# A normalisation's row statistics moved from VectorE to ScalarE and GpSimd in a gated attention block

## The diff under test

VectorE's scaling step now sums the row while it writes it (`accum_out`). GpSimd turns the sum into the negative mean and a scaled copy of it; ScalarE squares the scaled and shifted row with its own accumulator, which gives the variance. VectorE's two statistics instructions for this row are gone. The statistics of x after the addition stay on VectorE.

```diff
 def make_rstd(t, k):
     pool.wait_ge(rstd_in[k], t + 1)
-    pool.tensor_tensor(vareps[:, k:k + 1], mv[:, k, 1:2] if k else var0[:], eps_col[:], ALU.add).then_inc(rstd_eps[k], 1)
+    pool.tensor_tensor(vareps[:, k:k + 1], [var0[:], var1[:], mv[:, 2, 1:2]][k], eps_col[:], ALU.add).then_inc(rstd_eps[k], 1)
...
 def shift_mean(t, k, done):
     pool.wait_ge(rstd_done[k], t + 1)
-    pool.tensor_scalar(shifts[:, k:k + 1], mv[:, k, 0:1], rstd[:, k:k + 1], -1.0, ALU.mult,
-                       ALU.mult).then_inc(done, 1)
+    if k == 1:
+        pool.tensor_tensor(shifts[:, 1:2], amean[:], rstd[:, 1:2], ALU.mult).then_inc(done, 1)
+    else:
+        pool.tensor_scalar(shifts[:, k:k + 1], mv[:, k, 0:1], rstd[:, k:k + 1], -1.0, ALU.mult,
+                           ALU.mult).then_inc(done, 1)
+
+def attention_mean(t):
+    pool.wait_ge(o_used, t + 1)
+    pool.tensor_tensor(amean[:], asum[:], mean_col[:], ALU.mult).then_inc(amean_done, 1)
+    pool.wait_ge(amean_done, t + 1)
+    pool.tensor_tensor(amean_root[:], amean[:], root_col[:], ALU.mult).then_inc(aroot_done, 1)
...
     if live(t):                                  # GpSimd's list, after twice_silu
+        attention_mean(t)
         make_rstd(t, 1)
         shift_mean(t, 1, att_in)
         add_attention(t)
...
     scale_mid(NT - 5)
+    attention_mean(LAST)
     make_rstd(LAST, 1)
...
+def attention_variance(t):
+    act.wait_ge(aroot_done, t + 1)
+    act.activation(scratch[:], att[:], ACT.Square, scale=D ** -0.5, bias=amean_root[:],
+                   accum_out=var1[:]).then_inc(rstd_in[1], 1)
...
     if live(t):                                  # ScalarE's list
+        attention_variance(t)
         normalise_attention(t)
...
     quantise_z(NT - 5)
+    attention_variance(LAST)
...
-    dve.tensor_tensor(att[:].rearrange("p (h d) -> p h d", h=H), o_ps[:, :, 0:DH],
-                      rden[:].unsqueeze(2).to_broadcast([P, H, DH]), ALU.mult).then_inc(o_used, 1)
-    dve.wait_ge(o_used, t + 1)
-    norm_stats(att[:], 1)
+    dve.scalar_tensor_tensor(out=att[:].rearrange("p (h d) -> p h d", h=H), in0=o_ps[:, :, 0:DH], scalar=1.0,
+                             in1=rden[:].unsqueeze(2).to_broadcast([P, H, DH]), op0=ALU.mult,
+                             op1=ALU.mult, accum_out=asum[:]).then_inc(o_used, 1)

 def attention_scaled(t):                         # last tile only
-    dve.wait_ge(rstd_in[1], t + 1)
-    dve.scalar_tensor_tensor(out=att2[:], in0=att[:], scalar=mv[:, 1, 0:1], in1=gam[:],
-                             op0=ALU.subtract, op1=ALU.mult).then_inc(att2_done, 1)
+    dve.wait_ge(amean_done, t + 1)
+    dve.scalar_tensor_tensor(out=att2[:], in0=att[:], scalar=amean[:, 0:1], in1=gam[:],
+                             op0=ALU.add, op1=ALU.mult).then_inc(att2_done, 1)
```

More of the change, by code:

```diff
@@ L88, in gated_block @@
         rden = sb("rden", [P, H])
+        asum = sb("asum", [P, 1])
+        amean = sb("amean", [P, 1])
+        amean_root = sb("amean_root", [P, 1])
+        var1 = sb("var1", [P, 1])
         att = sb("att", [P, D])
@@ L239, in gated_block @@
         att2_done = sem("att2_done")
+        amean_done = sem("amean_done")
+        aroot_done = sem("aroot_done")
         att_in = sem("att_in")
```

## The computation

```python
def xattn(q, k, v, w, gamma, beta):              # 8 heads of 32
    probs = softmax(q @ k.T)                     # per head, no scaling
    probs = probs * (rank(-w) < 32)              # keep the 32 largest of w
    probs = probs / (probs.sum(-1) + 1e-5)
    out = (probs @ v)                            # 256 per row
    mu, var = out.mean(-1), out.var(-1)          # the statistics that the change moves
    return (out - mu) * rsqrt(var + 1e-5) * gamma + beta

x = x + tanh(g_xattn) * xattn(layernorm(x), ctx, ctx, fside, gamma, beta)
x = x + tanh(g_ffn) * ffn(layernorm(x))          # 8-bit rows x ternary w1, conv over rows, silu, ternary w2
```

## Where the time went without the edit

| what | value |
|---|---|
| median of 3 runs | 414.24 us (411.89 to 415.83) |
| the profiled execution's own time | 414.75 us |
| its span | 412.7 us |
| VectorE (DVE) busy | 351.3 us, 85% |
| TensorE (PE) busy | 298.7 us, 72% |
| GpSimd (POOL) busy | 279.2 us, 68% |
| ScalarE (ACT) busy | 249.3 us, 60% |
| chain that ended last, by engine | PE 31%, DVE 27%, POOL 17%, issue 9%, ACT 9% |
| mean granted TensorE clock | 0.852 of full |

### Profiler output for the unedited kernel

How to read it: one execution, slowest core, us unless ns; L and a number is a source line. 1 busy time by engine, 2 the same in 40 slices (tenths; PEclk the granted TensorE clock), 3 DMA queues, 4 the chain that set the end, 5 groups by cost and what they waited for, 6 DMA issues and landing times.

```text
span 412.7 us, 7666 instructions
## 1 busy us (share of the span) xinstructions
PE 298.7 (72%) x2060; PEld 259.2 (63%) x2060; DVE 351.3 (85%) x1737; ACT 249.3 (60%) x594; POOL 279.2 (68%) x494
## 2 busy tenths in 40 slices
PE   1365536596986978686868777788878686887974
PEld 1145335495875868485857675777668574876972
DVE  4989886879889998999899999989998999785351
ACT  3695854735547575757576756757575765552342
POOL 6265657947677878788687878786878787663111
PEclk9999955859589888988898999896988898887995
DMA  8950200202020110202020202020200200000001
GB/s 259 247 151 1 61 2 1 61 2 63 2 60 2 44 33 2 69 7 61 15 63 15 61 14 62 15 62 14 62 15 1 74 2 14 2 2 14 14 14 40
DMA packets 26682, 17.54 MB, mean 43 GB/s; under 512 B 3544, under 2 KB 26636, under 8 KB 26639
## 3 DMA queue, kind: packets, MB, share of 16 engines
q1 hardware_dynamic: 26639, 17.05, 15.2%
HBM read 14.95 MB, written 2.10 MB: 41 GB/s over the span
## 4 chain that ended last, share of the span: by engine, by line
PE 31%; DVE 27%; POOL 17%; issue 9%; ACT 9%; ACTq 0%; POOLq 0%; DVEq 0%
PE ps_a L656 12%; DVE wk L1085 11%; DVE top L1079 8%; POOL hid L407 5%; PE ps_o L681 4%; PE ps_b L711 4%; DVE negmax L1071 3%; POOL ex L399 2%; PE ps_s L588 2%; PE ps_b L603 2%; PE ps_o L620 2%; POOL rstd L376 2%; ACT ziT L890 2%; POOL keep L393 2%; PE ps_a L653 1%
## 5 line engine op out<-in xcount | busy, mean ns | idle before, releaser
L1085 DVE MATCH_REPLACE8 wk<-top,wk 128x154 f32<-128x154 f32 x384 | 111.5, 303 | 0.0
L656 PEld LDWEIGHTS ps_a<-diag,hid 128*128 128x128 f32 x720 | 102.3, 224 | 1.7 <-issue 0.2
L656 PE MATMUL ps_a<-diag,hid 128*128 128x128 f32 x720 | 101.6, 307 | 0.0
L1079 DVE MAX8 top<-wk 128x8 f32<-128x154 f32 x384 | 88.5, 303 | 0.0
L850 ACT ACTIVATE ex<-ps_s,negmax 128x154 f32<-128x154 f32 x128 | 48.1, 388 | 40.4 <-DVE negmax L1071 40.4
L407 POOL TENSOR_TENSOR hid<-hraw,dqrow 128x1024 f32<-128x1024 f32 x14 | 33.0, 2359 | 34.3 <-ACT dqrow L942 34.3
L588 PE MATMUL ps_s<-kbd,qT 128*128 128x308 f32 x128 | 45.1, 480 | 7.6 <-ACT ex L850 5.0
L603 PE MATMUL ps_b<-ident,ex 128*128 128x128 f32 x124 | 24.6, 333 | 21.7 <-ACT exT L856 21.2
L620 PEld LDWEIGHTS ps_o<-vmain,exT 128*128 128x128 f32 x256 | 38.5, 230 | 0.0
L620 PE MATMUL ps_o<-vmain,exT 128*128 128x33 f32 x256 | 37.8, 298 | 0.0
L1085 DVE MATCH_REPLACE8 wk<-top,wt 128x154 f32<-128x154 f32 x128 | 37.1, 304 | 0.0
(11 more groups left out here) (139 smaller groups left out, 656.2 us busy)
## 6 DMA issues: line engine op xcount, KB each, us to landing
wt<-in_fside_Bx8xSxS_dram SPq DMA_DIRECT2D x16, 616.0 KB, 4.4
out_dram<-res SPq DMA_DIRECT2D x16, 128.0 KB, 2.0
xs<-in_x_dram SPq DMA_DIRECT2D x1, 1792.0 KB, 9.2
hid<-in_L_ffn_w_dram SPq DMA_DIRECT2D x1, 1024.0 KB, 6.9
hid<-in_L_ffn_w_dram SPq DMA_DIRECT2D x2, 512.0 KB, 8.2
xs<-in_x_dram SPq DMA_DIRECT2D x1, 256.0 KB, 4.7
ctx_main<-in_ctx_dram SPq DMA_DIRECT2D x1, 256.0 KB
gam<-in_L_xattn_gamma_dram SPq DMA_DIRECT2D x1, 128.0 KB, 6.1
```

The source lines that it names most:

```text
L656: mm = pe.matmul(y[:, c * P:c * P + P], hid[:, c, col + k:col + k + P], diag[:, c, k], start=False, stop=(k == 2 and c == 4 * n + 3))
L1079: step(dve.max(top8[:, h], src[:, u, h]))
L1085: ins = dve.match_replace(wk[:, u, h], top8[:, h], src[:, u, h], KNOCKED)
```

## Expected

It took GpSimd's in-order work to bound most tiles and VectorE some: 12 us for 12 tiles, 0.9 us for the last, less about 4 us, gave +9 us. Forecast 423 us, 8 times in 10 between 411 and 431.

## On the chip

The edit cost 2.2% of the run time.

| what | before | after |
|---|---|---|
| median of 4 runs | 413.97 us (411.89 to 415.83) | 423.14 us (421.51 to 424.76) |
| the profiled execution's own time | 414.75 us | 421.51 us |
| its span | 412.7 us | 419.7 us |
| VectorE busy | 351.3 us | 343.1 us |
| GpSimd busy | 279.2 us | 283.5 us |

After is slower by a ratio of 1.0223, with a 95% interval of 1.0155 to 1.0291. VectorE did lose 8.2 us of work, and the kernel took 9.2 us longer by its median.

The account below looks back on a forecast made before the run.

Parts of the forecast that it names:

- the longer route: GpSimd, product to variance: two column steps, about 0.25 us each, ScalarE's square, 0.60 us, two handovers, about 0.1: 1.3 us.
- ScalarE's square with its accumulator's read: Ahead of GpSimd's variance step: GpSimd waits for it, 0.60 us from start to the end of the read.
- the cheaper shift: On GpSimd: takes 0.1 us off the 1.3 us added per tile, leaving 1.2 us.
- GpSimd's list is run strictly in order: GpSimd works in order, so masking, scales and hidden product move back too when the variance is late.
- The slack: GpSimd's spare time after the masking: about 0.2 us per tile absorbs delay, leaving 1.0 us, 12 us for 12 tiles.
- The credit for VectorE: Tiles that VectorE bounds: taking the statistics off it gives back about 4 us.
- The last tile's 0.9 us: Last tile: GpSimd's added steps cost 0.9 us, the size given where GpSimd had waited for the statistics.
- The rival: VectorE paces most tiles, GpSimd's delay fits its waits, most of 8 us returns: 408 us; faster by over 1% 0.13.

## Afterwards

### Why the prediction's total was right and two of its terms were not

The main cause: GpSimd works through its list in order, and after its 1024-wide product it now stands idle 0.71 us per tile for ScalarE's square, before it can go on to the variance, the masks and the scales of other tiles. In ten tiles from the middle of the loop these idle times come to 7.1 us, and the ten tiles took 7.1 us longer (228.29 against 221.16 us). GpSimd's own longer work there (2.8 us) was paid for the most part out of its waits for VectorE, which shrank by 2.0 us. Its wait of 2 us per tile for the hidden product's scale row took nothing up (20.3 us before, 20.1 us after), as that row and the product's other input follow from scales that GpSimd itself makes. With the square and its wait left out and GpSimd's two column steps kept, the kernel took 414.8 us. With the square kept and the mean made by VectorE, which lets the square begin about when GpSimd's product ends or earlier (0.2 us after its end in one tile, 1.2 us ahead of it in the next), it took 414.05 us. The kernel before took 413.5 us beside them, and the change 423.14 us in its own runs, where the kernel before took 413.97 us.

- The direction and its reason were right: the longer route lies on GpSimd, and it pushes masks, scales and hidden product back. From the product's start to the variance step the trace shows 3.49 us after and 2.31 us before in the tile read for the prediction, 1.18 us more (1.1 us as a mean of ten tiles), where the prediction said 1.3. ScalarE's square with its accumulator's read took 0.60 us as forecast, and the cheaper shift (0.19 against 0.26 us) gave 0.07 us back, forecast as 0.1.
- That GpSimd's list is run strictly in order carried the forecast. In the trace of after the first mask's input was released at 230.26 us, and the mask began at 233.36, behind the attention row's steps. The Trainium skill, "PSUM — Partial Sum Buffer", section "Engine vs sequencer instructions", calls the queues of ScalarE, VectorE and GpSimd strict FIFO; the trace agrees.
- The slack was mis-sized. The prediction took about 0.2 us off and charged 1.0 us per tile, 12 us for 12 tiles. Measured was 0.71 us per tile, 7.1 us for ten. The column steps alone, with the square and its wait left out, made GpSimd's route from the product to the variance 0.55 us longer and cost 0.07 us per tile: GpSimd's work grew by 2.7 us in the ten tiles and its waits fell by 2.8 us, of which 2.4 us were waits for VectorE. The prediction had counted the wait after the masking (0.24 us in the tile that it read, for the statistics of x) and not a second one later in the list, 0.25 us in the same pass, for VectorE's maximum of the normalised row (1.3 of 2.8 us in ten tiles).
- The credit for VectorE was wrong. The prediction let about 4 us come back "where VectorE is what bounds a tile". With VectorE's statistics left out and nothing put in their place the kernel took 413.05 us, a ratio to before of 0.9995 (0.9959 to 1.0031). With them put back into the changed kernel, their result unread, it took 422.37 us against 423.14. VectorE's idle time for the scores rose by 6.7 us in ten tiles when its work fell by 6.9 us.
- So the cost was put too high and the credit too high as well. Until the last row's addition to x the prediction charged 12.9 us, and that addition began 8.5 us later; 4 us were credited, and nothing came back. The two errors cancelled, so it is partly luck that +9 us forecast met +9.2 us measured. The last tile's 0.9 us was about 0.8 us: from GpSimd's last step ahead of it to the row's addition it took 2.39 against 1.58 us.
- The rival, 408 us if VectorE sets the pace of most tiles, is refuted by the same two runs. The Trainium skill, "Perfetto Trace Analysis", section "Identifying the Most-Contended Engine", goes by occupancy and says of the engine with the highest: "Optimize this engine first." VectorE had the highest here, 85%, and taking 6.9 us of work off it in ten tiles brought nothing measurable. The measurement decides for this kernel.

What stays open: with the mean on VectorE the kernel was 0.67% (0.17% to 1.18%) above the one before by the ratio, 0.13% by the medians of all runs (414.05 against 413.5 us), so how much of the loss is left isn't settled. In every second tile GpSimd waited 0.92 us there, and in the tile read the square stood behind exponentials in ScalarE's list. Moving the square ahead of them wasn't tried. The medians of the change and of the kernel before differ by 2 us more than the two profiled executions do (9.2 against 7.0 us), and no trace shows where these lie.

### What to carry to other kernels

Before work is taken off the busiest engine, look at whether the wait that ends last in the loop is that engine's; a kernel in which VectorE works 85% of the time gained nothing from losing its statistics. A value that an in-order engine needs should be made by another engine while the in-order one is still busy: a round trip that starts and ends on it is idle time for everything behind it in its list. A delay on such an engine is first paid out of the waits it already has, so count all of those over a whole period before pricing it per tile.

### What the runs showed of the hardware

The sum over the row was nearly free on VectorE: the scaling step took 0.42 us with its accumulator as without, and the read of the accumulator is an instruction of its own, 82 ns as a mean of 16. On ScalarE the same read took 188 ns as a mean of 16. The two statistics instructions that the sum replaced took 427 and 182 ns as means.
